# Attention with a top-2 expert layer: VectorE's routing steps re-placed, two on GpSimd, the q and k constants first, expert 0's weights loaded earlier

## What was changed

VectorE's steps get other slots: the statistics and norm of x (`STATS1`, `NORM1`), those of the residual (`STATS2`, `NORM2`) and the routing steps (`ROUTE`). The sum of the two choices (`sel`) and the cast of the places (`idx`) are made by GpSimd, whose two later weight splits also move. x of batch 0 is loaded ahead of the constants, x of the others three slots earlier. VectorE fills `kst` and `va` in GpSimd's place, and makes the constants of q and k before all others. Expert 0's weights and the dummy rows are transferred in round B - 2 and no longer after the rounds.

```diff
 Q_STACK, K_STACK = (-22, -17), (-18, -17)
-W_SCALE, W_SPLIT = (1, 5, 9), (2, 6, 10)
+W_SCALE, W_SPLIT = (1, 5, 9), (2, 9, 12)
 SCATTER = (49, 51, 53, 55)
 
-STATS1, NORM1 = ((-39, 2), (-38, 2)), ((-36, 2), (-35, 2))
-RESIDUAL, STATS2, NORM2 = (27, 1), ((27, 2), (28, 0)), ((30, 0), (30, 2))
-ROUTE = ((38, 0), (38, 2), (39, 0), (39, 2), (40, 0), (40, 2), (41, 0), (41, 2), (42, 0), (42, 2), (43, 0), (43, 2),
-         (47, 0), (47, 2), (48, 0), (48, 2))
+STATS1, NORM1 = ((-43, 2), (-42, 0)), ((-35, 0), (-35, 2))
+RESIDUAL, STATS2, NORM2 = (27, 1), ((28, 0), (29, 0)), ((30, 1), (30, 2))
+ROUTE = ((38, 0), (38, 2), (38, 3), (39, 0), (39, 2), (39, 3), (41, 0), (40, 0), (40, 2), (41, 2), (42, 0), (42, 2),
+         (47, 0), (47, 2), (48, 0))
+SEL_SLOT = 41
...
             def load_ctx_values(b):
                 wait(sp, pv_done, 4 * (b.n - 1))
+                if isinstance(b.n, int) and b.n == 0:
+                    sp.wait_ge(s_cleared, 2)
...
+            load_x(at(0))
...
+            def first_expert():
+
+                for par in (0, 1):
+                    sp.wait_ge(s_wst[par], 16 * (B // 2 - 2))
+                sp.dma_start(wb[0][:], wsplit[0:4].rearrange("q p c -> p q c")).then_inc(s_guess, 16)
+                sp.wait_ge(s_padrow, 1)
+                sp.dma_start(out[T:T + TS].rearrange("(s p) c -> p s c", p=128), padrow[:, :, 0:C]).then_inc(s_dummy, 16)
+                sp.dma_start(slots[E * REGION:].rearrange("(s p) c -> p s c", p=128), padrow[:]).then_inc(s_dummy, 16)
...
-                    if n := due(b, h, -45):
+                    if (n := due(b, h, -48)) and not (isinstance(n.n, int) and n.n == 0):
                         load_x(n)
...
+                    if isinstance(b.n, int) and (b.n, h) == (B - 2, 6):
+                        first_expert()
...
-            sp.wait_ge(s_padrow, 1)
-            sp.dma_start(out[T:T + TS].rearrange("(s p) c -> p s c", p=128), padrow[:, :, 0:C]).then_inc(s_dummy, 16)
-            sp.dma_start(slots[E * REGION:].rearrange("(s p) c -> p s c", p=128), padrow[:]).then_inc(s_dummy, 16)
-            sp.wait_ge(s_dummy, 32)
...
-            sp.dma_start(wb[0][:], wsplit[0:4].rearrange("q p c -> p q c")).then_inc(s_guess, 16)
...
-            chain(pool.memset(va[:], 1.0))
-            for hp in (0, 1):
-                chain(pool.memset(kst[64 * hp + 32:64 * hp + 64], MSCALE))
...
+                    pool.wait_ge(idxf_ready, b.n + 1)
+                    settle(pool, pool_waits_over)
+                    pool.tensor_copy(idx[:, b.par], idxf[:]).then_inc(idx_ready, 1)
...
-                    if n := due(b, h, -37):
+                    if n := due(b, h, -41):
...
+                    if n := due(b, h, SEL_SLOT):
+                        pool.wait_ge(oh_ready, n.n + 1)
+                        settle(pool, pool_waits_over)
+                        pool.tensor_tensor(sel[:], oh[:, 0], oh[:, 1], ALU.add).then_inc(sel_ready, 1)
...
+                    if isinstance(b.n, int) and b.n == 0:
+                        pe.wait_ge(s_made, 2)
...
+            dve.memset(kst[:], MSCALE).then_inc(s_cleared, 1)
+            dve.memset(va[:], 1.0).then_inc(s_cleared, 1)
+
+            def halves(w, src):
                 link(dve.tensor_copy(w[:, 0], src))
                 link(dve.tensor_tensor(w[:, 1], src, w[:, 0], ALU.subtract))
-            for r in (0, 32):
-                link(dve.tensor_copy(bp[r:r + 1], braw[r:r + 1]))
-            dve.tensor_tensor(bp[32:33], braw[32:33], bp[32:33], ALU.subtract).then_inc(s_made, 1)
-            dve.wait_ge(s_tanh, 2)
-            link(dve.tensor_scalar(bitf[:], tgf[:], 1.0 / (WS * WS), None, ALU.mult))
-            link(dve.tensor_copy(tgf[:], bitf[:]))
+
+            def first_constants():
+                dve.wait_ge(s_const, 224)
+                link(dve.tensor_scalar(wraw[:, :, 0:256], wraw[:, :, 0:256], D ** -0.5, None, ALU.mult))
+                halves(wq, wraw[:, :, 0:256])
+                halves(wk, wraw[:, :, 256:512])
+                dve.sem_inc(s_made, 1)
+
+            def other_constants():
+                halves(wv, wraw[:, :, 512:768])
+                halves(wp, praw[:])
+                dve.wait_ge(s_pmade, 2)
+                for r in (0, 32):
+                    link(dve.tensor_copy(bp[r:r + 1], braw[r:r + 1]))
+                dve.tensor_tensor(bp[32:33], braw[32:33], bp[32:33], ALU.subtract).then_inc(s_made, 1)
+                for n in (0, 1):
+                    link(dve.tensor_scalar(slot_num[:, n:n + 1], iscr[:, 0:1], float(128 * n), None, ALU.add))
+                link(dve.tensor_copy(tok_of[:], tok_i[:]))
+
+                link(dve.tensor_scalar(iscr[:, 11:12], iscr[:, 0:1], 3, None, ALU.logical_shift_right))
+                link(dve.tensor_copy(candf[:], iscr[:, 11:12]))
+                link(dve.tensor_scalar(candf[:], candf[:], 128.0, None, ALU.mult))
+                link(dve.tensor_copy(tokT[:], tokTi[:]))
+                link(dve.tensor_scalar(tokT[:], tokT[:], candf[:, 0:1], None, ALU.add))
+                link(dve.tensor_copy(iota8[:], iscr[:, 1:9]))
+                link(dve.tensor_copy(tnum[:], iscr[:, 16:16 + NT + 1]))
+                link(dve.tensor_scalar(iscr[:, 256:384], iscr[:, 128:256], 7, None, ALU.bitwise_and))
+                link(dve.tensor_scalar(same_expert[:], iscr[:, 256:384], 0.0, None, ALU.is_equal))
+                link(dve.tensor_scalar(region_at[:], iota8[:], float(REGION), None, ALU.mult))
+                dve.tensor_scalar(padrow[:, :, C], slot_num[:], float(T), None, ALU.add).then_inc(s_padrow, 1)
+                dve.wait_ge(s_tanh, 2)
+                link(dve.tensor_scalar(bitf[:], tgf[:], 1.0 / (WS * WS), None, ALU.mult))
+                link(dve.tensor_copy(tgf[:], bitf[:]))
...
                 elif step == 5:
-                    link.note(dve.tensor_tensor(oh[:].rearrange("p c t e -> p t c e"), bc(best_at[:, :, 0:2], 3, [128, 2, 2, 8]),
-                                                iota8[:].unsqueeze(1).unsqueeze(1).to_broadcast([128, 2, 2, 8]), ALU.is_equal))
+                    dve.tensor_tensor(oh[:].rearrange("p c t e -> p t c e"), bc(best_at[:, :, 0:2], 3, [128, 2, 2, 8]),
+                                      iota8[:].unsqueeze(1).unsqueeze(1).to_broadcast([128, 2, 2, 8]), ALU.is_equal).then_inc(oh_ready, 1)
+                elif step == 6:
                     link.note(dve.tensor_copy(row[:, par, :, C + 3], best_at[:, :, 0]))
-                elif step == 6:
-                    dve.tensor_tensor(sel[:], oh[:, 0], oh[:, 1], ALU.add).then_inc(sel_ready, 1)
...
                     link.note(dve.tensor_tensor(seen[:], seen[:], sel[:, 1], ALU.add))
                     link.note(dve.tensor_tensor(flat(ohq), flat(oh), bc(pos[:].rearrange("p t e -> p (t e)"), 1, [128, 2, 16]), ALU.mult))
-                elif step == 14:
-                    link.note(dve.tensor_reduce(idxf[:], ohq[:], AX, ALU.add))
                 else:
-                    dve.tensor_copy(idx[:, par], idxf[:]).then_inc(idx_ready, 1)
+                    wait(dve, idx_ready, b.n)
+                    dve.tensor_reduce(idxf[:], ohq[:], AX, ALU.add).then_inc(idxf_ready, 1)
...
+                    if isinstance(b.n, int) and (b.n, h) == (-3, 8):
+                        first_constants()
+                    if isinstance(b.n, int) and (b.n, h) == (-2, 0):
+                        other_constants()
```

More of the change, by code:

```diff
@@ L329, in flamingo_block @@
         s_pmade = sem("pool_const_made")
+        s_cleared = sem("rows_cleared")
         s_tanh = sem("tanh_done")
@@ L358, in flamingo_block @@
         pv_done, ot_out = sem("pv_done"), sem("turned_out_copied")
-        ex_ready, sel_ready, idx_ready = sem("router_exp"), sem("sel_ready"), sem("idx_ready")
+        ex_ready, oh_ready, sel_ready = sem("router_exp"), sem("choice_ready"), sem("sel_ready")
+        idxf_ready, idx_ready = sem("places_ready"), sem("idx_ready")
         s_cnt, s_gt, s_gtc, s_count, s_cnt_in, s_lim, s_limin = (
@@ L507, in stack @@
                 sp.wait_ge(saved, 32 * (b.n + 1))
+                if isinstance(b.n, int) and b.n == 0:
+                    sp.wait_ge(s_cleared, 1)
                 for hp in (0, 1):
@@ L807, in body @@
                         act.wait_ge(filled, use(n, "v") + 1)
+                        if isinstance(n.n, int) and n.n == 0:
+                            act.wait_ge(s_cleared, 2)
                         wait(act, pv_done, 4 * (n.n - 1))
@@ L1005, in step @@
                     last.then_inc(filled, 1)
+            pe.wait_ge(s_pmade, 2)
             pe.wait_ge(s_made, 1)
-            pe.wait_ge(s_pmade, 2)
             def body(b):
@@ L1230, in route @@
                 elif step == 10:
+                    dve.wait_ge(oh_ready, b.n + 1)
                     link.note(dve.tensor_tensor(ohp[:].rearrange("p c t e -> p t c e"), oh[:].rearrange("p c t e -> p t c e"),
@@ L1235, in route @@
                 elif step == 12:
+                    dve.wait_ge(sel_ready, b.n + 1)
```

## The program it belongs to

```python
# 32 batches of 256 tokens of 256 values; 77 context keys and values of each batch come in ready
def xattn(x, context, w_qkv, w_proj, b_proj):        # 16 heads of 16
    q, k, v = split_heads(x @ w_qkv.T)
    extra_k, extra_v = split_heads(context)           # no projection
    k = concatenate([extra_k, k]); v = concatenate([extra_v, v])
    attn = softmax(einsum('bhnd,bhmd->bhnm', q * D ** -0.5, k))
    return einsum('bhnm,bhmd->bhnd', attn, v) @ w_proj.T + b_proj

def ffn(x, router_gate, gate_w, up_w, down_w):       # 8 experts, 2 of them for each token
    T = 8192; cap = int(1.25 * ((T * 2 + 7) // 8))    # 2560
    probs = softmax(x @ router_gate)
    topw, topi = top_k(probs, 2); topw /= topw.sum(-1) + 1e-9
    gates = zeros((T, 8)).at[arange(T)[:, None], topi].set(topw)
    top_g, tok_idx = top_k(gates.T, cap)
    xe = x[tok_idx]
    h = silu(xe @ gate_w) * (xe @ up_w)               # 256 -> 1024 for each expert
    return zeros_like(x).at[tok_idx].add((h @ down_w) * top_g[..., None])

x = x + tanh(g_xattn[0]) * xattn(layernorm(x), ctx_2048, ...)
x = x + tanh(g_ffn[0]) * ffn(layernorm(x), ...)
```

## The kernel as it stood

| what | value |
|---|---|
| profiled execution, its span | 2189.38 us, 2187.1 us |
| busy over the span: PE, DVE, ACT, POOL | 92%, 66%, 48%, 39% |
| busy in 120 to 160 us: PE, DVE, ACT, POOL | 37.59, 32.21, 31.19, 23.95 of 40 us |
| PE busy in 0 to 20, 20 to 40, 40 to 60 us | 0.00, 5.14, 11.11 us |
| POOL's fill of `kst` (two), starts at 4.88 us | 9.20 us |
| PE's waits for VectorE's residual step, 100 to 900 us | 35.2 us in 29, the longest 1.6 us |
| DVE, sum of the choices (`sel`, L1222), 100 to 900 us | mean 1113 ns, x29 |
| DVE, scores' maximum (`negall`, L1182), 100 to 900 us | mean 835 ns, x474 |
| PE busy in 940 to 960, 960 to 980 us | 8.65, 2.61 us |
| `wb<-wsplit`, 3072 KB, from issue to landing | 11.6 us |

### Its profile

How to read it: one execution, slowest core, us unless ns; L and a number is a source line. 1 busy time by engine, 2 the same in 40 slices (tenths; PEclk the granted TensorE clock), 3 DMA queues, 4 the chain that set the end, 5 groups by cost and what they waited for, 6 DMA issues and landing times. The chain is left out here.

```text
span 2187.1 us, 59924 instructions
## 1 busy us (share of the span) xinstructions
PE 2013.9 (92%) x19025; PEld 1513.6 (69%) x19025; DVE 1446.5 (66%) x4597; ACT 1054.9 (48%) x2812; POOL 843.0 (39%) x934
## 2 busy tenths in 40 slices
PE   2999999999999999949959999999999999999998
PEld 1455555555555555427748888888888888888887
DVE  2588888888888888648845555555555555555554
ACT  0577777777777777613323333333333333333333
POOL 4466776677777777420032112121121211211212
PEclk9999999999999999859989999999999999999999
DMA  2455665555656555351025242332422422424222
GB/s 73 140 174 179 184 180 178 177 181 180 183 182 182 183 182 178 101 200 43 16 35 149 34 112 66 92 88 36 144 34 34 144 34 38 143 35 144 34 34 29
DMA packets 217697, 248.98 MB, mean 114 GB/s; under 512 B 58914, under 2 KB 200996, under 8 KB 217636
## 3 DMA queue, kind: packets, MB, share of 16 engines
q1 hardware_dynamic: 191044, 212.54, 31.3%
q0 software_dynamic: 26592, 35.67, 9.6%
HBM read 326.22 MB, written 101.22 MB: 195 GB/s over the span
## 5 line engine op out<-in xcount | busy, mean ns | idle before, releaser
L865 PE MATMUL pair<-eTh,wb 128*128 128x256 f16 x4544 | 683.6, 273 | 1.5 <-DVE eTl L1393 1.5
L852 ACT ACTIVATE sg<-pair 128x256 f32<-128x256 f32 x568 | 218.2, 384 | 712.3 <-PE pair L865 712.3
L1480 DVE TENSOR_TENSOR h<-sg,pair 128x256 f32<-128x256 f32 x568 | 239.3, 421 | 462.3 <-ACT sg L852 461.4
L751 POOL DMA_INDIRECT out<-y,toki x130 | 202.1, 1554 | 836.2 <-DVE y L1403 784.5
L865 PEld LDWEIGHTS pair<-eTh,wb 128*128 128x128 f16 x4544 | 445.7, 99 | 52.7 <-DVE eTl L1393 1.9
L1182 DVE TENSOR_REDUCE negall<-pair 128x2 f32<-128x666 f32 x512 | 427.2, 835 | 75.5 <-PE pair L865 72.4
L865 PE MATMUL pair<-eTl,wb 128*128 128x256 f16 x2272 | 434.5, 273 | 0.0
L783 ACT ACTIVATE p<-self_ps 128x512 f32<-128x512 f32 x512 | 305.1, 596 | 248.2 <-PE self_ps L865 246.2
L865 PE MATMUL o_ps<-wb,hh 128*128 128x256 f16 x1120 | 229.7, 273 | 22.5 <-DVE hl L1398 22.5
L865 PE MATMUL pair<-kst,qst 48*128 48x333 f16 x1024 | 237.0, 314 | 5.0 <-DMA kst<-k_turn 3.3
L865 PEld LDWEIGHTS pair<-eTl,wb 128*128 128x128 f16 x2272 | 222.7, 98 | 26.2
(11 more groups left out here) (249 smaller groups left out, 2995.3 us busy)
## 6 DMA issues: line engine op xcount, KB each, us to landing
wb<-wsplit SPq DMA_DIRECT2D x73, 3072.0 KB, 11.6
wsplit<-wout SPq DMA_DIRECT2D x32, 768.0 KB, 4.1
xe<-slots SPq DMA_DIRECT2D x72, 260.0 KB, 2.7
kst<-k_turn SPq DMA_DIRECT2D x128, 126.0 KB, 2.6
qst<-q_turn SPq DMA_DIRECT2D x128, 96.0 KB, 2.2
k_turn<-ks SPq DMA_DIRECT2D x32, 336.0 KB, 2.6
xb<-x SPq DMA_DIRECT2D x32, 256.0 KB, 2.9
q_turn<-qs SPq DMA_DIRECT2D x32, 256.0 KB, 2.2
```

Of the source, the lines that this page charges most:

```text
L751: pool.indirect_dma_start(out=out[:], out_offset=bass.IndirectOffsetOnAxis(ap=toki[:, t.par, s:s + 1], axis=0), in_=y[:, t.par, s], in_off ...
L852: act.activation(sg[:, c % 2], bank[c % 4 // 2][:, c % 2, 0:TS], ACT.Silu, scale=1.0 / WS).then_inc(silu_done, 1)
L865: return pe.matmul(out_, l, r, start=start, stop=stop, **kw)
L1480: dve.tensor_tensor(h32[:, c % 2], sg[:, c % 2], bank[c % 4 // 2][:, c % 2, TS:2 * TS], ALU.mult).then_inc(mult_done, 1)
```

## Expected

The prediction took TensorE to bound the attention, its largest steady wait being for VectorE's residual step. From 2192.8 us it took 16 (start) and 23 (rounds) and added 2.5 (end): about 2156 us, between 2136 and 2178.

## Timing with the edit

The kernel now needs 2.5% less time.

The changed kernel takes 2133.3 us (median of 4 runs, 2132.08 to 2136.88) against 2192.2 us before: a ratio of 0.9748, with a 95% interval of 0.9728 to 0.9768.

What follows compares the result with a forecast made beforehand.

Steps and rivals of the forecast that it cites:

- Start: Before TensorE's first matmul: earlier weights and q/k constants bring it from 31.40 to about 15 us, saving 16 us.
- Rounds: Steady attention rounds: less VectorE work before the residual step removes most of TensorE's 1.2 us wait; 0.8 us in 29 rounds, 23 us.
- the fuller slots 5 to 8 and 13: VectorE's slots that receive the moved steps: their load cuts the gain counted to 0.8 us a round.
- the way to the other side: Norms, statistics and a maximum meet in slot 13; TensorE loses 1 us a round net, giving 2206 us; slower: chance 0.03.
- the prediction's own 2.5 us for the end: After the start and rounds: +2 us for the early load's delays and +0.5 us for two hops to GpSimd.
- What leaves VectorE: Slots before the residual: the choices' sum (1.11 us), x's statistics (0.73, 0.24), a 0.51 us product and second statistics go.
- Early load: Expert 0's weights, 3 MB loaded during rounds: off the path at the end, may delay a stack or two, +2 us.
- The last step: Last routing: two hops to GpSimd cost +0.5 us.

Runs made afterwards that it cites:

- the new start alone: The kernel before with x of batch 0 loaded first, x of the others three slots earlier, fills on VectorE, constants of q and k first: 2175.69 us.

## Review

### Why the prediction was right in kind and too small

**The main cause.** The medians differ by 58.9 us and the two traced executions by 52.0 us; of these, 41.7 us come from the 28 steady rounds. They come from the new slots of VectorE's and GpSimd's steps. With the new start alone (old slots, late load) the kernel took 2175.7 us and a round 27.0 us. The new slots and the early load on top, the two small steps still on VectorE, gave 2133.7 us and 25.58 us, the same as the full change (2133.3 us, 25.63 us). The early load is not the cause: without it the rounds of the changed kernel take 25.63 us too. The old slots with the two steps on GpSimd gave 2157.0 us and 26.65 us. So the slots are enough, and the two steps on GpSimd gain something only where the slots are old.

In a round VectorE was late twice: the wait for the residual step, which empties the tile of the value projection, fell from 1.22 to 0.37 us (36.3 us in all before, 10.9 us after), and the turned outputs, which need a bank that VectorE's maxima empty, start 0.34 us sooner. Two copies of 0.64 us on average put ahead of the residual step brought the round back from 25.63 to 27.06 us. Which of the moved slots matter is not shown: with x's statistics four slots earlier and the gates' product and sum later in slot 11, and no other slot changed, most rounds took 26.6 to 26.8 us.

**Start: right.** The prediction said that TensorE's first matmul would come at about 15 us and that 16 us would be saved. It came at 15.42 us, not 31.40 us; the first residual step was 15.5 us sooner, and with the new start alone 15.7 us sooner.

**Rounds: the mechanism right, the term mis-sized.** The prediction counted 0.8 us in each of 29 rounds, 23 us, because it took the wait of 1.2 us for the residual step for all that could be gained and then struck off a third for the slots that became fuller. Measured were 1.37 us a round and 41.7 us in all, and with that the 2133.3 us lie 3 us below the range of 2136 to 2178 us. Three things were off. First, the wait was not all: in six rounds that took 8.2 us less, it gave 5.1 us, and the turned outputs, which wait for VectorE's maxima, started 0.34 us sooner in each, 2.0 us. Half of that is in the recorded waits; the rest, and the last 1 us, lie in shorter busy spans of TensorE (151.01 and 148.39 us), whose ends are modelled. Second, the fuller slots 5 to 8 and 13 cost nothing that TensorE waited for: no wait for x's norm or the second norm appears in the steady rounds after, so the way to the other side, a TensorE that waits for x in slot 13 and a kernel of 2206 us (a sum that leaves out the prediction's own 2.5 us for the end), did not occur. Third, three rounds before took 1.3 us longer than the others, as TensorE's clock was granted at half for 3.4 us in each. The rounds from 331 to 387 us before, with the granted clock third from last:

```profile
331.43:358.46 27.03, 25.18 (x263) 14.47 (x263) 22.75 (x65) 19.43 (x51) 18.95 (x25) 1.00 0.61 181
358.46:386.77 28.31, 26.40 (x263) 14.87 (x263) 23.46 (x65) 19.43 (x51) 18.92 (x25) 0.94 0.56 172
```

In the second of them the low clock begins about 1 us after the 1.22 us wait for the residual step. The change leaves no such round, which is about 4 us of the 41.7 us. The prediction had no term for it.

**What leaves VectorE: wrong in part.** The prediction counted 1.11 us for the sum of the choices, x's statistics, a product of 0.51 us and the second statistics as taken from in front of the residual step. The sum is small: it took 0.19 us on average where GpSimd did not hold it. The rest is time in which it was held by GpSimd's split, and that falls on whichever short step stands there next. With the sum on GpSimd and the old slots, a copy took 0.68 us and a product 0.87 us, the wait for the residual step stayed (1.26 us against 1.22 us), and a round fell by 0.35 us only. The second statistics had stood behind the residual step already (497.04 us, the residual step 496.16 us), and the product only moved from slot 11 to slot 10, still ahead of it. The sum of the gates, which had stood behind the residual step with 0.18 us, moved in front of it and took 1.07 us there; the prediction has no term for it.

**Early load: right in sign, its size not settled.** The prediction put the load off the path that ends the stage and charged 2 us for its delays. Nothing was gained behind the rounds (1238.0 us against 1237.7 us). With expert 0's weights loaded after the rounds the changed kernel took 2130.6 us and not 2133.3 us, medians of four whose ranges overlap. In the traced executions the last three rounds took 75.4 us and not 80.2 us, but that of the full change was the slowest of its four, and the kernel with two copies ahead of the residual step took 80.9 us for them without the early load. The load does delay small transfers: where the sum and the cast stood on VectorE, TensorE stood for 5.35 us, as the reading back of 2 KB was issued 11.5 us after its write and not 1.2 us. How much is such delay and how much the low clock in that round stays open: in the changed kernel the clock fell at about 830 us, some 1 us before the load was issued, and with the load after the rounds it did not fall there.

The last step, 0.5 us for the hops to GpSimd, is not told apart from nothing: the end grew by 0.36 us, and in the other traces it took 1236.2 to 1237.7 us.

### What to carry to other kernels

Where one engine's wait repeats each round, sum all that stands in the late engine's queue between its last idle time and the step waited for, and look for its other late steps too: here the round gained 0.34 us at the maxima beside the 0.85 us at the residual step. A tiny VectorE instruction that lasts as long as GpSimd's instruction beside it is a held one: moving it away shifts the hold to its neighbour, so the two engines' slots must be moved against each other. A prefetch of megabytes is worth placing early only if its landing is what ends last; here it was not, and it stood in the same queue ahead of 2 KB that the attention needed.

### What the runs showed of the hardware that was not expected

- VectorE's steps of 128x2 to 128x32 elements take 0.15 to 0.2 us alone and up to 1.2 us when GpSimd works beside them: the long ones end within about 0.1 us of GpSimd's instruction. This took sums and products of two SBUF operands, and copies and casts too: a copy of 128x2 took 0.68 us in the steady rounds with the old slots and the sum on GpSimd, to the end of an indirect transfer's issue. Half of the copies of 128x512 took 0.41 to 0.43 us, most of the others 0.88 us. Maxima over 128x666 in PSUM (0.83 us) and the statistics (0.41 us) stayed as they were. The Trainium skill, GPSIMD Engine Reference, section 1 (Specifications), says that GpSimd's SBUF interfaces are shared with VectorE, with contention for instructions in a 2-port mode or with two SBUF inputs. These traces agree: the sum of two SBUF tiles took 1.11 us against 0.19 us, and the maximum, with one PSUM input, did not change.
- The granted clock fell to half, for 3.4 us, in some steady rounds: 3 of 28 before, 5 with the new start alone, 6 with the two copies. In these TensorE waits 1.2 us or more for the residual step. But with the old slots and the two steps on GpSimd it waits 1.26 us there and no steady round showed a fall, and with x's statistics and the gates' steps alone moved, where no wait in the steady rounds is over 1 us, seven rounds did, one of them for 6.8 us. So the length of a wait does not settle it. With waits of 0.4 us (the full change) none fell.
- A transfer of 2 KB that otherwise released the next in 1.2 us took 9 to 11.5 us behind 3 MB and two of 256 KB issued from the same queue. The Trainium skill, DMA: Bandwidth & Descriptors, section Queues, rings and completion order, says that each DMA engine takes a queue's descriptors in the order of its ring. The trace agrees, with 11.5 us against 1.2 us for the same pair of transfers.
